# Cross-attention in two offset halves of eight heads, with the row shift in the stacked operands

**Profiler page.** One profiled execution on the slowest core, in us unless ns is written; L12 is line 12 of the kernel. 1 busy time (PEld: TensorE's weight loads), 2 busy tenths in 40 slices (PEclk: granted clock), 3 DMA queues, 4 the chain that ended last, 5 costly groups with the idle time before them and its releaser, 6 DMA issues.

```text
span 3139.5 us, 63715 instructions
## 1 busy us (share of the span) xinstructions
PE 2768.2 (88%) x19784; PEld 2122.6 (68%) x19784; DVE 2021.2 (64%) x4484; ACT 1269.6 (40%) x2724; POOL 1038.7 (33%) x1176
## 2 busy tenths in 40 slices
PE   2899998998999957999999995799999999999998
PEld 2677777877777745776776764566666666666665
DVE  5656666566566536777777775466666666666665
ACT  1333333333333313343343332345555455554554
POOL 2234334334343244444444441122222222222221
PEclk8999999999999979999999998899999999999999
DMA  5554544544545317778777773445544455544552
GB/s 143 109 103 99 107 93 106 107 97 100 101 99 108 58 49 147 164 160 164 161 157 163 159 161 96 88 89 104 100 96 94 89 100 101 98 94 94 99 104 52
DMA packets 351726, 346.33 MB, mean 110 GB/s; under 512 B 120008, under 2 KB 329072, under 8 KB 351536
## 3 DMA queue, kind: packets, MB, share of 16 engines
q1 hardware_dynamic: 318576, 251.58, 43.7%
q0 software_dynamic: 30288, 92.08, 10.5%
q10 hardware_dynamic: 2800, 1.88, 0.2%
HBM read 219.56 MB, written 124.78 MB: 110 GB/s over the span
## 4 chain that ended last, share of the span: by engine, by line
PE 56%; DVE 13%; DMA 12%; issue 9%; SPq 7%; ACT 2%; POOL 2%; DVEq 0%; ACTq 0%; POOLq 0%
PE score L1122 22%; PE dense L1122 15%; PE work L1122 11%; DMA k_stack<-k_d 8%; DVE top L861 6%; PE o_ps L1122 6%; SPq L421 5%; SPq L431 2%; DVE qhl L836 2%; DMA q_stack<-shift_t 2%; PE work L1134 1%; DVE score L883 1%; PE work L1252 1%; ACT probs L664 1%; DVE xn L828 1%
## 5 line engine op out<-in xcount | busy, mean ns | idle before, releaser
L664 ACT ACTIVATE probs<-score 120x512 f32<-120x512 f32 (+1 forms) x1024 | 601.6, 599 | 791.9 <-PE score L1122 783.1
L861 DVE TENSOR_REDUCE top<-score 128x4 f32<-128x480 f32 (+1 forms) x1024 | 660.8, 669 | 397.9 <-PE score L1122 389.3
L1122 PE MATMUL score<-k_stack,q_stack 96*128 96x240 f32 (+1 forms) x1536 | 485.5, 390 | 52.3 <-DMA k_stack<-k_d 28.0
L1122 PE MATMUL dense<-parts_w,turned_parts 128*128 128x512 f32 (+1 forms) x1920 | 493.3, 376 | 0.5 <-DVE att L905 0.5
L1122 PE MATMUL score<-q_stack,k_stack 96*120 96x256 f32 (+1 forms) x2048 | 445.9, 305 | 18.3 <-DMA q_stack<-shift_t 17.3
L1122 PEld LDWEIGHTS score<-q_stack,k_stack 96*120 96x120 f32 (+1 forms) x2048 | 316.4, 186 | 167.2 <-issue 104.6
L883 DVE TENSOR_SCALAR score<-score 120x512 f32<-120x512 f32 x256 | 175.5, 697 | 327.5 <-PE score L1122 327.4
L1122 PEld LDWEIGHTS score<-k_stack,q_stack 96*128 96x128 f32 x1536 | 298.0, 196 | 130.1 <-DVE top L861 63.6
L1122 PEld LDWEIGHTS dense<-parts_w,turned_parts 128*128 128x128 f32 x1920 | 327.0, 190 | 57.5 <-issue 13.0
L1122 PE MATMUL dense<-turned_parts,parts_w 128*128 128x256 f32 x2304 | 312.8, 286 | 7.5 <-POOL turned_parts L515 7.5
L1122 PE MATMUL score<-shift_t,sel 128*120 128x256 f32 x1024 | 300.2, 375 | 0.0
(11 more groups left out here) (168 smaller groups left out, 4420.9 us busy)
## 6 DMA issues: line engine op xcount, KB each, us to landing
q_stack<-q_d SPq DMA_DIRECT2D x576, 128.0 KB, 4.7
q_d<-qhl SPq DMA_DIRECT2D x192, 256.0 KB, 2.2
k_stack<-k_d SPq DMA_DIRECT2D x192, 128.0 KB, 7.5
k_stack<-k_d SPq DMA_DIRECT2D x384, 60.0 KB, 5.9
x_d<-y SPq DMA_DIRECT2D x64, 256.0 KB, 2.2
x_in<-x_d POOLq DMA_DIRECT2D x64, 256.0 KB, 5.9
x_res<-x_d POOLq DMA_DIRECT2D x64, 256.0 KB, 4.8
k_d<-khl SPq DMA_DIRECT2D x64, 256.0 KB, 2.2
```

The costliest lines, as they stand in the source:

```text
L664: act.activation(probs[0:KQ[L], u % NPR, :], score[0:KQ[L], u % 2, :], ACT.Exp, scale=SCALE)\
L861: dve.tensor_reduce(top[:, t, heads * j:heads * (j + 1)], score[:, u % 2, 0:heads * keys].rearrange("p (h k) -> p h k", h=heads), AX.X, AL ...
L1122: return pe.matmul(dst, lhs, rhs, start=start, stop=stop, skip_group_check=True)
```

**Starting point.**

- time, median of 3 runs: 3161.36 us (3156.3 to 3162.63)
- profiled execution, its time: 3141.2 us
- profiled execution, its span: 3139.5 us
- PE busy: 2768.2 us (88%)
- PEld busy: 2122.6 us (68%)
- DVE busy: 2021.2 us (64%)
- ACT busy: 1269.6 us (40%)
- POOL busy: 1038.7 us (33%)

**Reference program.**

```python
def xattn0(query, ctx, mask):                    # 16 heads of 16
    q, k, v = heads(query @ wq.T + bq), heads(ctx @ wk.T + bk), heads(ctx @ wv.T + bv)
    scores = clip(einsum('bhqd,bhkd->bhqk', q, k) / 4, -100, 100)
    attn = softmax(where(mask == 0, -inf, scores))
    return join(einsum('bhqk,bhkd->bhqd', attn, v)) @ wo.T + bo

def ffn0(x):                                     # c runs over the 32 batch items in order
    c = sigmoid(x @ wf.T + c @ uf.T + bf) * c + sigmoid(x @ wi.T + c @ ui.T + bi) * tanh(x @ wc.T + c @ uc.T + bc)
    return tanh(x @ wo.T + c_final @ uo.T + bo)

def xattn1(query, ctx, group_prob, mask):
    logits = einsum('bhqd,bhkd->bhqk', q, k) / 4 + (1 - mask) * -1e9
    return join(einsum('bhqk,bhkd->bhqd', softmax(logits) * group_prob, v)) @ wo + bo

x = x + tanh(g_xattn[0]) * xattn0(layernorm(x), ctx, mask0)
x = x + tanh(g_ffn[0]) * ffn0(layernorm(x))
x = x + tanh(g_xattn[1]) * xattn1(layernorm(x), ctx, group_prob, mask1)
x = x + tanh(g_ffn[1]) * ffn1(layernorm(x))      # self-attention + top-2 of 8 experts
```

**Patch.** In L0 and L1 the sixteen heads of an item are worked on in two halves of eight. A half's four units of row maxima, its shift (`shift_half`), and its four units of scores (`second`) are separate phases, and the phases of the two halves and of neighbouring items are interleaved: a step of the loop does the maxima of heads 0 to 7 of item m, then the scores of heads 8 to 15 of item l with other matmuls between, then the maxima of heads 8 to 15 of m, the recurrence's work, and the scores of heads 0 to 7 of m. The shift of each half goes to rows 96 to 99 of `q_stack` by four DMAs (`move_half`), and `shifted`, `sel` and the loading of `sel` are gone; the matching ones in `k_stack` are set at the start. `masked` stays in L1 alone. In L0 the clip becomes one operation that reads the shifted scores from PSUM, takes the maximum with a constant and the minimum with the mask, and writes `probs` in SBUF, and the exponential runs in place there; the negated maximum is limited to 20 / SCALE instead of 100 / SCALE. `mask_k` and `prob_k` get two slots, the projection of the attention moves from `work` to `dense`, and the attended output of an item is finished one step later. The SyncE queue stores the keys before it moves the first half's shift and loads the stacks, and moves the second half's shift behind those loads. L2 keeps its code.

```diff
+        def tile_of(u):
+            return u % 4 // 2, 2 * (u // 4) + u % 2
...
+            def move_half(L, slot, m, g):
+                sp.wait_ge(shift_t_ready.sem, shift_t_ready.at(L, m, g + 1))
+                half = PAIRS // 2
+                for par in range(2):
+                    for part in range(2):
+                        row_at = STACK + 2 * par + part
+                        at = PAIRS * part + par
+                        sp.dma_start(q_stack[row_at:row_at + 1, slot, half * g:half * (g + 1)].bitcast(F32),
+                                     shift_t[at:at + PAIRS - par:2, g, :].bitcast(F32))\
                             .then_inc(shift_moved.sem, 16)
...
+            def cross_body(L, slot, m, n, l, r, p):
                 if n is not None:
                     for part, ready in ((0, qh_ready), (1, ql_ready)):
                         store_parts(L, n, part, qhl, ready, q_d[L], S)
-                if L == 2 and m is not None:
-                    move_shifts(2, slot, m)
+                    for part, ready in ((0, kh_ready), (1, kl_ready)):
+                        store_parts(L, n, part, khl, ready, k_d[L], S2)
+                if m is not None:
+                    move_half(L, slot, m, 0)
+                if n is not None:
+                    load_stacks(L, 1 - slot, n)
+                if r is not None:
+                    store_y(L, r)
+                if L == 1 and p is not None:
+                    sp.wait_ge(x2_ready.sem, x2_ready.at(1, p))
+                    sp.dma_start(tokens(x2_d[p]), x2[:]).then_inc(x2_stored.sem, 16)
+                if m is not None:
+                    move_half(L, slot, m, 1)
+                if L == 0 and r is not None:
+                    sp.wait_ge(hx_ready.sem, hx_ready.at(0, r))
+                    sp.dma_start(tokens(hx_d[r]), hx[:]).then_inc(hx_stored.sem, 16)
...
+            def shift_half(L, m, g):
+                half = slice(PAIRS * g, PAIRS * (g + 1))
+                parts = shift_hl[:, :, H * g:H * (g + 1)].rearrange("p t (a h) -> p t a h", a=2)
+                dve.wait_ge(tops_read.sem, tops_read.at(L, m, 4 * (g + 1)))
+                if L == 0:
+                    link(dve.tensor_scalar(top2[:, :, half], top[:, :, half], -1.0, FLOOR, ALU.mult, ALU.min))
+                    dve.wait_ge(dve_chain, chain.at())
+                    link(dve.tensor_scalar(top2[:, :, half], top2[:, :, half], -CLIP, None, ALU.max))
+                else:
+                    link(dve.tensor_scalar(top2[:, :, half], top[:, :, half], -1.0, None, ALU.mult))
+                dve.wait_ge(shift_t_made.sem, shift_t_made.at(L, m - 1, g + 1))
+                dve.wait_ge(dve_chain, chain.at())
+                link(dve.tensor_copy(parts[:, :, 0], top2[:, :, half]))
+                dve.wait_ge(dve_chain, chain.at())
+                dve.tensor_tensor(parts[:, :, 1], top2[:, :, half], parts[:, :, 0].bitcast(F32), ALU.subtract)\
+                    .then_inc(shift_ready.sem, 1)
+            def clip(slot, m, u):
+                dve.wait_ge(scores_made.sem, scores_made.at(0, m, u + 1))
+                if u == 0:
+                    dve.wait_ge(mask_k_ready.sem, mask_k_ready.at(0, m))
+                if u >= NPR:
+                    dve.wait_ge(pv_made.sem, pv_made.at(0, m, u - NPR + 1))
+                else:
+                    dve.wait_ge(pv_made.sem, pv_made.at(0, m - 1, u + NPR + 1))
+                dve.scalar_tensor_tensor(probs[0:S2, u % NPR, :].rearrange("p (a q) -> p a q", a=2),
+                                         score[0:S2, u % 2, :].rearrange("p (a q) -> p a q", a=2), FLOOR - CLIP,
+                                         mask_k[0:S2, slot, :].unsqueeze(1).to_broadcast([S2, 2, S]),
+                                         ALU.max, ALU.min).then_inc(clipped.sem, 1)
...
             def cross_body(L, slot, m, n, l, r, p):
-                for u in range(8):
+                bounded = clip if L == 0 else group
+                for u in range(4):
                     if m is not None:
                         maximum(L, m, u)
...
+                    if u in (1, 2) and r is not None:
+                        attended(L, r, tiles=(u - 1,))
+                if m is not None:
+                    shift_half(L, m, 0)
+                if n is not None:
+                    queries_low(L, n)
+                for u in range(4, 8):
+                    if l is not None:
+                        bounded(1 - slot, l, u)
                     if u == 5 and n is not None:
...
+                        keys_low(L, n)
+                    if u == 6 and r is not None:
+                        add_bias(L, r)
+                        add_rows(L, r)
+                for u in range(4, 8):
                     if m is not None:
...
+                        maximum(L, m, u)
+                    if u == 4 and L == 0 and r is not None:
+                        cell_rows(r)
+                    if u == 6 and n is not None:
+                        values(L, 1 - slot, n)
+                if m is not None:
+                    shift_half(L, m, 1)
+                if L == 0 and r is not None:
+                    cell_rows_low(r)
+                if p is not None:
+                    stats_of(L, p)
+                for u in range(4):
+                    if m is not None:
+                        bounded(slot, m, u)
+                    if u == 1 and p is not None:
                         normalised(L, p)
-                if l is not None:
-                    add_rows(L, l)
...
+            def second(L, slot, m, u, before):
+                g, i = divmod(u, 4)
+                read = clipped if L == 0 else probs_ready
+                if i == 0:
+                    pe.wait_ge(shift_moved.sem, shift_moved.at(L, m, 64 * (g + 1)))
+                if i == 0 and L == 1:
+                    pe.wait_ge(mask_k_ready.sem, mask_k_ready.at(1, m))
+                if i < 2 and before is not None:
+                    pe.wait_ge(tops_read.sem, tops_read.at(L, before, u - 1 if g else u + 7))
+                else:
+                    pe.wait_ge(read.sem, read.at(L, m, u - 1))
+                ins = stacked(L, slot, u)
+                if L == 1:
+                    ins = masked(slot, u)
+                ins.then_inc(scores_made.sem, 1)
...
-                depth = SHIFTED if L == 2 else STACK
                 for par in range(2):
                     ins = mm(score[0:kq, u % 2, par * S:(par + 1) * S],
-                             k_stack[0:depth, slot, j, par, kt * P:kt * P + kq], q_stack[0:depth, slot, j, :],
-                             start=par == 0, stop=L == 2)
+                             k_stack[0:SHIFTED, slot, j, par, kt * P:kt * P + kq], q_stack[0:SHIFTED, slot, j, :],
+                             start=par == 0, stop=L != 1)
                 return ins
-            def masked(u):
+            def masked(slot, u):
                 return mm(score[0:S2, u % 2, :].rearrange("p (a q) -> p a q", a=2), identb[0:S2, 0:S2],
-                          mask_k[0:S2, :].unsqueeze(1).to_broadcast([S2, 2, S]), start=False, stop=False)
-            def shifted(u):
...
+                          mask_k[0:S2, slot, :].unsqueeze(1).to_broadcast([S2, 2, S]), start=False, stop=True)
...
+            def first_half(L, slot, m, n, l, r):
+                for u in range(4):
                     if m is not None:
                         tops(L, slot, m, u)
-                    if u == 1 and n is not None:
+                    if u == 1 and l is not None:
+                        products(L, 1 - slot, l, 2)
+                    if u == 1 and r is not None:
+                        turn_attended(L, r)
+                    if u == 2 and n is not None:
                         turn_rows(L, n)
-                    if L == 0 and u == 3 and l is not None:
-                        turn_attended(0, l)
-                    if u == 4 and n is not None:
-                        queries(L, n)
+                if n is not None:
+                    queries(L, n)
+                if r is not None:
+                    turn_back(L, r)
                 if n is not None:
                     keys(L, n)
+                if l is not None:
+                    second(L, 1 - slot, l, 4, m)
+                    second(L, 1 - slot, l, 5, m)
                 if r is not None:
...
+                    att_project_half(L, r, 0)
+                if l is not None:
+                    second(L, 1 - slot, l, 6, m)
+                if r is not None:
+                    att_project_half(L, r, 1)
+                if l is not None:
+                    products(L, 1 - slot, l, 4)
+                    second(L, 1 - slot, l, 7, m)
+                if m is not None:
+                    shift_half(L, m, n, 0)
                 if n is not None:
                     vals(L, n)
...
+            def second_half(L, slot, m, n, l, r):
+                cell_r = r if L == 0 else None
+                for u in range(4, 8):
```

(93 more changed lines are left out.)

318 lines of the change are left out of this document (140 added, 178 removed).

**Outcome.** The edit cost 9.6% of the run time.

The changed kernel takes 3461.88 us (median of 4 runs, 3455.28 to 3469.75) against 3158.83 us for the kernel before (4 runs): the ratio is 1.096, with a 95% interval of 1.093 to 1.0991. It is 303 us slower. The profiled execution takes 3469.75 us, its span is 3468.1 us, and the granted TensorE clock over the span is 0.902, where the kernel before had 0.976.

The account below looks back on a forecast made before the run. The prediction took TensorE to bound L0 and L1, with other engines near once matmul work goes. Over 32 items, savings of 208 us in L0 and 80 in L1 made 288 us, giving 2875 us, 2795 to 2965.

Parts of the forecast that it names:

- TensorE bounds the kernel where the change acts: L0 and L1: TensorE busy 275 of 300 us and 189 of 200 us, against 190 and 153 us for VectorE.
- 2.5 us a step: L1: predicted saving, to 21 us a step, as VectorE and the DMA engines at 18 us each come near.
- the busy share of the DMA engines: L1: DMA engines busy 78% of 23.5 us, 18 us a step, so L1 cannot take all of its 4.7 us.
- 7.9 us a step off L0 and 4.7 off L1: PE work removed: `shifted` and `masked` rows in L0, 145 us in 18 items; `shifted` in L1, 79.8 us in 17.
- 6.5 us a step: L0: predicted saving, to 26.5 us a step, with PE and VectorE both near 22 us and waiting on each other.
- VectorE's price: L0: three-operand clip at 827 ns instead of 697, 1 us more a step; halved shift operations add some tenths.
- The slow way that the forecast named: Second half's shift moves queue behind stack loads; 7.5 us exposed a step gives near 3240 us; chance of slower 0.04.
- the edges of the deeper pipeline: Edges of the deeper pipeline over the items: may give back a few us of the 288 us saved.

**Why the prediction was wrong.**

The forecast was 2875 us, 2795 to 2965, and the kernel took 3461.88.

**What bounds L1.** The step that failed was "TensorE bounds the kernel where the change acts", for L1. The PE was busy 189 of 200 us there, but a second limit stood beside it: the chain from an item's first row maximum through the next item's keys, their store, twelve stack loads and their landing back to a first row maximum, 23.1 us with no more than about 0.2 us to spare. Leaving the selection matmuls out of the kernel before showed it: L0 went from 32.3 to 30.7 us a step, L1 stayed at 23.0, and the PE began to wait for the loads, about 1 us a step. So nothing could be won in L1 by removing matmuls, where the forecast had 2.5 us a step. The forecast counted the transfers by the busy share of the DMA engines, 18 us of a step, as one more engine that comes near; that store, issue and landing follow one another was in no term of its sum.

**What made it slower.** The main cause of the measured outcome is that the change lengthens this loop in L1: its step goes from 23.0 to 32.6 us, 297 of the 329 us by which the two profiled executions differ (the medians differ by 303). With the same loads issued, but into memory that nothing waits for, the step fell back to 24.8 us. In a stretch where it takes 33.7 us instead of 23.1, the growth has four parts. The moves of the first half's shift stand in the SyncE queue in front of the loads, 2.8 us; with the shift added by matmuls again, and the two halves kept, the step fell by 4.4 us to 28.2, part of it because the landing shortened too, to 7.4 us. The landing takes 8.9 instead of 5.9 us, since GpSimd's transfers now run among the loads; with five of them cut to one partition it was 6.0 us and the step 29.9. The keys' store comes later behind the first maximum, 11.7 instead of 8.6 us, of which 1.8 is the clock that falls while the PE waits: with matmuls that only fill the wait it was 9.9 us and the step 30.8. The other 1.3 us were not taken apart. And the second half of the keys' store waits 1.7 us more for the low part, which VectorE makes behind two products; this was read from the trace and not tried alone. The loads of an item also have to wait for the scores of heads 8 to 15 of the item whose slot they take, which the offset has moved to the middle of the step; these did not hold the loads: they end 3.7 us before the loads begin in the changed kernel, and with the moves gone from the queue the loads followed the end of the store's issue by 1.65 us, as in the kernel before, where those scores are long done.

**The row shift by DMA.** In the kernel before, with its one block of maxima and one of scores, the moves alone raised the step of L1 from 23.0 to 26.9 us: the PE waited 4.0 us for them in each. The offset halves without the moves raised it to 28.2. In the changed kernel the offset hides part of the moves, but 2 us a step of waiting for them are left, ahead of a longer wait for the loads; with nothing waiting for the loads they were 2.4 us of a step of 24.8. Issuing the moves behind the loads was not tried.

**The worth of the removed matmuls.** The forecast took 7.9 us a step off L0 and 4.7 off L1, from the busy time of two groups. These busy times overlap with those of the neighbouring groups, as one unit of L0 in the kernel before shows (start and duration):

```profile
719.03 0.38 PE L1122 MATMUL score<-mask_k,identb 120*120 120x512 bf16 x1
719.06 0.59 PE L1122 MATMUL score<-shift_t,sel 128*120 128x256 f32 x2
719.49 0.40 PE L1122 MATMUL score<-q_stack,k_stack 96*120 96x256 f32 x2
```

The next matmul starts 0.46 us behind the mask's start, where the durations of mask and shift add up to 0.97. By such starts mask and shift take 3.7 us a step in L0, and leaving out the shift alone gave 1.65 us a step instead of the 4.7 of its group. The Trainium skill says in Perfetto Trace Analysis, section "Identifying the Most-Contended Engine", that the busy share of matmuls is not a good measure of how close a kernel is to its roofline, because pipelined matmuls look smaller in the trace. No run here bears on the roofline; what they show is that the busy time of one group is no price for leaving it out either, as it was too large by a factor of nearly three.

**L0.** The forecast was 6.5 us a step, and 0.6 was measured. The term that was mis-sized is the removed work, 3.7 us instead of 7.9. Of the 3.7 us of removed work, 1.5 went into new waits. In 400 to 1000 us of L0 (19 steps) the PE now waits

```profile
PE dense L1235 <- DVE turned_parts L1057: 46.5, 19, 2.6
PE score L1235 <- DVE probs L991: 24.6, 18, 1.5
```

which is 3.7 us a step, against 47.5 us in 18 steps, 2.6, for the two waits of the kernel before; with two smaller waits, of 4.0 and 3.1 us in all, it is 4.1, so 1.5 more. And the gates behind the first of these waits start at the lower clock (0.64 in the first row, 1.00 in the second):

```profile
717.50:722.00 4.50, 4.23 (x24) 4.26 (x25) 1.22 (x6) 0.00 (x0) 1.67 (x3) 0.64 1.08 185
722.00:727.00 5.00, 5.00 (x45) 4.96 (x44) 2.72 (x5) 3.49 (x8) 0.76 (x1) 1.00 1.15 148
```

```profile
717.77 4.42 PE L1235 MATMUL dense<-turned_parts,parts_w 128*128 128x256 f32 x24 [2.31 <-DVE turned_parts L1057]
...
725.79 1.57 PE L1235 MATMUL dense<-turned_parts,parts_w 128*128 128x256 f32 x12
```

24 of their matmuls took 4.42 us there, and 12 of them 1.57 us later in the step, so 1.3 us more in this step. What is left, 3.7 - 1.5 - 1.3 = 0.9 us, is near what was measured. This sum was read from the traces and not tried.

**The other terms.** VectorE's price was not the error: the new clip takes 687 ns, less than the 827 that the forecast gave it. The slow way that the forecast named, moves that queue behind the stack loads, is the reverse of what happened: the loads queue behind the moves of the first half. At the edges of the deeper pipeline, where the forecast expected to give back a few us, the changed kernel lost about 40: 12 at the first item of L0 and 28 between L1 and L2.

**What to carry to other kernels.**

When an engine is busy 95% of a stage, look for a loop across items that is just as long before pricing what the engine is spared: follow one item's data from its load to the next item's load, stores, DMA issue and landing included. Its terms always add up to the step, so look at the slack between them: in L1 of the kernel before, the loads had landed by about 0.2 us when the matmul that needed them began. A reordering that adds no work to any engine can still lengthen that loop, by standing small transfers in front of large ones in the same queue, or by moving other transfers beside them. Price a removed matmul by the distance from its start to the next start, or by leaving it out, and not by the busy time of its group.

**What the runs showed of the hardware.**

The waits of 5 to 8 us in L1 cost the PE its clock. In the step of the changed kernel whose PE stands idle from 1609.4 to 1616.7 us, the stretch with the first maxima has a granted clock of 0.50, the lower of the two levels (1.2 GHz); the next stretch has 0.81, and the one behind it the full 2.4 GHz:

```profile
1610.00:1615.00 5.00, 0.00 (x0) 0.00 (x0) 0.69 (x1) 0.03 (x1) 0.00 (x0) 0.66 1.10 186
1615.00:1620.00 5.00, 3.30 (x22) 1.95 (x22) 1.31 (x2) 0.00 (x0) 1.26 (x1) 0.50 0.42 131
1620.00:1625.00 5.00, 4.69 (x28) 4.02 (x25) 2.91 (x9) 1.19 (x2) 0.00 (x0) 0.81 0.00 0
1625.00:1630.00 5.00, 5.00 (x33) 4.28 (x31) 2.24 (x5) 3.82 (x9) 1.57 (x1) 1.00 0.39 129
```

The first row maximum's mask matmul took 0.58 us there, and 0.38 in the kernel before.

Issuing is not small beside the transfer. Four moves of 4 KB hold the SyncE queue for 2.47 us, nearly as long as six loads of 128 KB each with 2.87, and the twelve loads are issued over 5.7 us, as long as the 5.9 us that the last needs to land. The Trainium skill says in DMA: Bandwidth & Descriptors, section "Issuing engines are not separate DMA queues", that transfers started by different engines run on the same 16 DMA engines and interleave; the runs agree, since GpSimd's transfers drew out the landing of SyncE's loads from 6.0 to 8.9 us. The same section of the Trainium skill calls the time that issuing takes usually small beside the transfer; here the measured times differ from that.
